# Two orders of work of a Perceiver kernel: maxima ahead of statistics, steps of one tiling joined, mask rows by transfers

**Profiler page.** One profiled execution on the slowest core, in us unless ns is written; L12 is line 12 of the kernel. 1 busy time (PEld: TensorE's weight loads), 2 busy tenths in 40 slices (PEclk: granted clock), 3 DMA queues, 4 the chain that ended last, 5 costly groups with the idle time before them and its releaser, 6 DMA issues. The chain is left out here.

```text
span 3733.4 us, 103978 instructions
## 1 busy us (share of the span) xinstructions
PE 3021.3 (81%) x36990; PEld 2577.0 (69%) x36990; DVE 2553.5 (68%) x7510; ACT 1931.4 (52%) x4178; POOL 788.9 (21%) x849
## 2 busy tenths in 40 slices
PE   3349999999999995666539999999999999944398
PEld 3338888888888884445427878888788888733266
DVE  5558888888888882676647777777777777646311
ACT  1136666666766662333215666666666666622121
POOL 0222333233332320000031221222122212100123
PEclk8669999999999996777659999999999999966599
DMA  2132323323232312000011111111111111031471
GB/s 63 47 90 79 84 80 82 84 79 83 79 85 81 84 36 70 12 23 23 12 45 38 41 42 41 40 44 40 40 41 44 40 40 43 18 121 56 153 206 23
DMA packets 246318, 226.61 MB, mean 61 GB/s; under 512 B 80068, under 2 KB 239077, under 8 KB 245680
## 3 DMA queue, kind: packets, MB, share of 16 engines
q1 hardware_dynamic: 232480, 208.39, 20.3%
q0 software_dynamic: 13328, 11.56, 1.0%
HBM read 187.00 MB, written 33.42 MB: 59 GB/s over the span
## 5 line engine op out<-in xcount | busy, mean ns | idle before, releaser
L1867 ACT ACTIVATE xb_P<-xb_sc 124x1024 f32<-124x1024 f32 (+1 forms) x416 | 405.6, 1023 | 426.8 <-PE xb_sc L1959 426.8
L2029 DVE CUSTOM_DVE_ANT_0 xb_junk<-xb_ring,xb_mbias 128x372 bf16<-128x372 f32 (+2 forms) x1024 | 526.0, 571 | 99.3 <-PE xb_ring L1936 95.0
L1936 PE MATMUL xb_ring<-xb_khi,xb_qhi 32*128 32x372 f32 (+2 forms) x1024 | 404.0, 439 | 45.7 <-DVE xb_kf L2014 16.8
L879 PE MATMUL xa_acc<-xa_raw,xa_P 124*128 124x193 f32 x1664 | 315.6, 330 | 7.2 <-ACT xa_P L754 7.2
L1959 PE MATMUL xb_sc<-xb_qs,xb_kf 32*124 32x128 f32 x6656 | 317.3, 271 | 0.0
L2014 DVE COPY xb_kf<-xb_ring 128x372 f32<-128x372 f32 (+2 forms) x256 | 138.6, 571 | 244.3 <-ACT xb_khi L1831 239.2
L1907 PE MATMUL xb_ring<-xb_xst,xb_whi 128*128 128x372 f32 (+2 forms) x768 | 262.8, 369 | 43.8 <-DVE xb_xst L2008 38.0
L1907 PE MATMUL xb_ring<-xb_whi,xb_xst 128*124 128x256 f32 (+1 forms) x1248 | 284.4, 291 | 3.1 <-DVE xb_maxes L2029 0.6
L1936 PEld LDWEIGHTS xb_ring<-xb_khi,xb_qhi 32*128 32x128 f32 x1024 | 180.7, 183 | 152.9 <-DVE xb_maxes L2029 57.7
L1959 PEld LDWEIGHTS xb_sc<-xb_qs,xb_kf 32*124 32x124 f32 x6656 | 282.7, 182 | 0.0
L879 PEld LDWEIGHTS xa_acc<-xa_raw,xa_P 124*128 124x128 f32 x1664 | 266.4, 189 | 18.5 <-ACT xa_P L754 12.4
(11 more groups left out here) (433 smaller groups left out, 7783.1 us busy)
## 6 DMA issues: line engine op xcount, KB each, us to landing
xa_raw<-in_ctx SPq DMA_DIRECT2D x64, 279.0 KB
ex_w<-in_W SPq DMA_DIRECT2D x16, 1024.0 KB, 11.5
xa_raw<-in_ctx SPq DMA_DIRECT2D x32, 372.0 KB
xa_xTr<-in_ctxT SPq DMA_DIRECT2D x64, 186.0 KB
xb_raw<-in_ctxT SPq DMA_DIRECT2D x64, 186.0 KB, 2.5
xa_xTr<-in_ctxT SPq DMA_DIRECT2D x32, 248.0 KB, 2.8
xb_raw<-in_ctxT SPq DMA_DIRECT2D x32, 248.0 KB
xa_mask<-in_mask SPq DMA_DIRECT2D x32, 200.1 KB
```

Of the source, the lines that this page charges most:

```text
L879: i = nc.tensor.matmul(acc[:, o, :], w, raw[0:KEYS, t3, t, :], start=t == 0 and o == 0, stop=t == NKT - 1, skip_group_check=True)
L1867: nc.scalar.activation(P[0:w, pbuf(t, p), :].rearrange("p (r n) -> p r n", r=4), sc[0:w, :, half], ACT.Exp).then_inc(sem("exped"), 1)
L1936: i = nc.tensor.matmul(bank[:, 0:w], qhi[r, p, o, 128 * s:128 * s + 128], khi[r, p, o, k0:k0 + w], start=True, stop=True)
L2029: v.tensor_tensor_reduce(out=junk[:, k, 0:w], in0=ring[f % 3][:, 0:w], in1=mbias[:, p, k0:k0 + w], scale=1.0, scalar=-3.0e38, op0=ALU.add, ...
```

**Old kernel.**

| | us |
|---|---|
| median of 3 runs (3730.59 to 3732.14) | 3732.11 |
| the profiled execution | 3735.25 |
| its span, first to last instruction | 3733.4 |
| TensorE matmul busy in the span | 3021.3 (81%) |
| VectorE busy | 2553.5 (68%) |
| ScalarE busy | 1931.4 (52%) |
| GpSimd busy | 788.9 (21%) |

**Task.**

```python
x = x + xattn0(ctx, layernorm(x), mask0)     # latent: 4 heads of 64, keys = layernorm(ctx) rows and the 64 latents
x = x + linear_attention(layernorm(x)); x = x + bit_linear_ffn(layernorm(x))
x = x + xattn1(layernorm(x), ctx, mask1)     # wide: 16 heads of 16, keys = ctx rows
x = x + laplacian_attention(layernorm(x)); x = x + routed_experts(layernorm(x))

q, k, v = split(x @ Wq), split(ctx @ Wk), split(ctx @ Wv)
scores = where(mask, q @ k.T * scale, -max)
out = softmax(scores) @ v
```

**Modification.** Latent stage: at the end of the round, Y of chunk 3 moves from ahead of B 6 to behind X 2, so that VectorE takes the maxima of A 3 and AL and joins them first; YA and YB of chunk 3 follow behind K 0 and RS 0.

Wide stage: a new order of the round, in which two B's stand side by side between two A's, or single A's between PV's, V's and K's. Its TensorE steps in order: V0 0; A 0, B 0, B 1, A 1; K 1, V1 0; A 2, B 2, B 3, A 3; PV 0; A 4; PV 1; A 5; PV 2, PV 3; A 6, B 4, B 5, A 7; K 2, V0 1; PV 4; A 8, B 6, B 7, A 9; K 3, F1; PV 5; B 8, A 10; V1 1; B 9, A 11; V0 2; A 12; PV 6 to 8; V1 2; A 13, B 10, B 11, A 14; V0 3; PV 9; A 15, B 12; PV 10; V1 3, K 0; PV 11, PV 12; M. That is 29 changes of tiling a round. The round's batch of each fill is now worked out from its place in the list. The four `augk` rows are copied from `mbias` by four transfers of SyncE's queue in step Q1 instead of computed by GpSimd.

```diff
@@ -464,9 +464,9 @@ latent_cross_attention
-                  ("B", 5), ("PV", 4), ("A", 2), ("Yn", 2), ("STn", 1), ("Xn", 1), ("KT", 3), ("YAn", 2), ("SEn", 1), ("YBn", 2), ("Yn", 3),
-                  ("B", 6), ("PV", 5), ("A", 3), ("AL", 0), ("STn", 2), ("Xn", 2), ("mred", 0), ("YAn", 3), ("SEn", 2), ("YBn", 3),
-                  ("Kn", 0), ("RSn", 0), ("PV", 6), ("M", 0), ("F0", 0)]
+                  ("B", 5), ("PV", 4), ("A", 2), ("Yn", 2), ("STn", 1), ("Xn", 1), ("KT", 3), ("YAn", 2), ("SEn", 1), ("YBn", 2),
+                  ("B", 6), ("PV", 5), ("A", 3), ("AL", 0), ("mred", 0), ("STn", 2), ("Xn", 2), ("Yn", 3), ("SEn", 2),
+                  ("Kn", 0), ("RSn", 0), ("YAn", 3), ("YBn", 3), ("PV", 6), ("M", 0), ("F0", 0)]
@@ -1608,32 +1608,39 @@ wide_cross_attention
-        ROUNDS = [("Ln", 0), ("Ln", 1), ("A", 0), ("B", 0), ("A", 1), ("B", 1), ("A", 2), ("X", 2), ("K", 1), ("F1", 0), ("PV", 0),
-                  ("A", 3), ("B", 2), ("A", 4), ("B", 3), ("S", 3), ("K", 2), ("V0", 0), ("F2", 0), ("Q2", 0), ("PV", 1), ("PV", 2),
-                  ("A", 5), ("B", 4), ("A", 6), ("B", 5), ("A", 7), ("X", 3), ("V1", 0), ("V0", 1), ("PV", 3), ("PV", 4),
-                  ("A", 8), ("B", 6), ("A", 9), ("B", 7), ("A", 10), ("Sn", 0), ("K", 3), ("V1", 1), ("Qn", 0), ("PV", 5), ("PV", 6),
-                  ("A", 11), ("B", 8), ("A", 12), ("B", 9), ("Xn", 0), ("Sn", 1), ("V0", 2), ("V1", 2), ("PV", 7), ("PV", 8),
-                  ("A", 13), ("B", 10), ("A", 14), ("B", 11), ("A", 15), ("Sn", 2), ("V0", 3), ("V1", 3), ("mred", 0), ("PV", 9), ("PV", 10),
-                  ("B", 12), ("Q1n", 0), ("Xn", 1), ("Kn", 0), ("M", 0), ("PV", 11), ("PV", 12), ("F0", 0)]
+        ROUNDS = [("Ln", 0), ("Ln", 1), ("V0", 0), ("X", 2), ("A", 0), ("B", 0), ("B", 1), ("A", 1), ("Q2", 0), ("K", 1), ("V1", 0),
+                  ("A", 2), ("B", 2), ("B", 3), ("S", 3), ("A", 3), ("PV", 0), ("A", 4), ("PV", 1), ("A", 5), ("PV", 2), ("PV", 3),
+                  ("A", 6), ("B", 4), ("B", 5), ("A", 7), ("X", 3), ("K", 2), ("Sn", 0), ("V0", 1), ("PV", 4), ("A", 8), ("B", 6),
+                  ("B", 7), ("A", 9), ("K", 3), ("F1", 0), ("PV", 5), ("B", 8), ("A", 10), ("V1", 1), ("B", 9), ("A", 11), ("V0", 2),
+                  ("Qn", 0), ("A", 12), ("F2", 0), ("PV", 6), ("PV", 7), ("PV", 8), ("V1", 2), ("A", 13), ("Sn", 1), ("B", 10), ("B", 11),
+                  ("A", 14), ("V0", 3), ("PV", 9), ("Xn", 0), ("A", 15), ("Sn", 2), ("B", 12), ("Xn", 1), ("mred", 0), ("PV", 10),
+                  ("V1", 3), ("Q1n", 0), ("Kn", 0), ("PV", 11), ("PV", 12), ("F0", 0), ("M", 0)]
...
-        for kind, c in ROUNDS[turn:] + ROUNDS[:turn]:
+        def behind(kind, n):
+
+            return (-2 if kind in OF_B else -3 if kind in ("F1", "F2") else 0 if kind in OF_NEXT else -1) + (n < turn)
+
+        for at in range(turn, turn + len(ROUNDS)):
+            kind, c = ROUNDS[at % len(ROUNDS)]
+            d = behind(kind, at % len(ROUNDS))
...
@@ -1752,9 +1759,17 @@ SyncE
                 if kind == "Q2" and not last:
                     sp.wait_ge(sem("qs"), nth(n, 1, 0))
                     wait_apart(sp)
-                    sp.wait_ge(sem("augk"), nth(n, 4, 3))
+                    sp.wait_ge(sem("mbias"), nth(n, 1, 0))
                     wait_apart(sp)
                     load_small(n + 1)
+                if kind == "Q1":
+                    sp.wait_ge(sem("mbias"), nth(n, 1, 0))
+                    if not (isinstance(n, int) and n < 2):
+                        wait_apart(sp)
+                        sp.wait_ge(sem("s_ps"), (n - 1) * NPAIR)
+                    wait_apart(sp)
+                    for r in range(4):
+                        sp.dma_start(augk[32 * r:32 * r + 1, p, :], mbias[32 * r:32 * r + 1, p, :]).then_inc(sem(f"augk{p}"), 16)
@@ -1794,16 +1809,6 @@ GpSimd
-                    pool.wait_ge(sem("mbias"), nth(n, 1, 0))
-                    if not (isinstance(n, int) and n < 2):
-                        pool.wait_ge(sem("s_ps"), (n - 1) * NPAIR)
-                    wait_apart(pool)
-                    for k in range(4):
-                        r = 32 * k
-                        nc.gpsimd.tensor_scalar(augk[r:r + 1, p, :], mask8[r:r + 1, :], -1.0, some[r:r + 1, 1:2], ALU.add, ALU.mult).then_inc(sem("augk"), 1)
-                        pool.wait_ge(sem("augk"), nth(n, 4, k))
-                        wait_apart(pool)
@@ -1947,7 +1952,7 @@ TensorE, B of tile 0
-                        pe.wait_ge(sem("augk"), nth(n, 4, 3))
+                        pe.wait_ge(sem(f"augk{p}"), 32 * n - 32 * p + 64)
```

More of the change, by code:

```diff
@@ L1623, in wide_cross_attention @@
         turn = ROUNDS.index(("Kn", 0))
-        for kind, c in ROUNDS[turn:] + ROUNDS[:turn]:
+        def behind(kind, n):
[3 more added lines that the diff above has]
+            d = behind(kind, at % len(ROUNDS))
             if kind in ("Kn", "K"):
-                FILLS += [(("K", c, o), "kf", 8, 2 * c + o, 0) for o in range(2)]
+                FILLS += [(("K", c, o), "kf", 8, 2 * c + o, d) for o in range(2)]
             elif kind == "V0":
-                FILLS += [(("V", c, 0), "val", 8, 2 * c, 0)]
+                FILLS += [(("V", c, 0), "val", 8, 2 * c, d)]
             elif kind == "V1":
-                FILLS += [(("V", c, 1), "val", 8, 2 * c + 1, 0)]
+                FILLS += [(("V", c, 1), "val", 8, 2 * c + 1, d)]
             elif kind == "A":
-                FILLS += [((kind, c, o), "maxed", 32, 2 * c + o, 0) for o in range(2)]
+                FILLS += [((kind, c, o), "maxed", 32, 2 * c + o, d) for o in range(2)]
             elif kind == "M":
-                FILLS += [((kind, c, 0), "augq", 1, 0, -1)]
+                FILLS += [((kind, c, 0), "augq", 1, 0, d)]
             elif kind == "F1":
-                FILLS += [((kind, c, 0), "lden", 1, 0, -2)]
+                FILLS += [((kind, c, 0), "lden", 1, 0, d)]
         while len(FILLS) % len(ring):
```

**Effect.** The edit saved 3.8% of the run time.

The changed kernel takes 3589.5 us (median of 4 runs, 3587.6 to 3592.7) where the kernel before takes 3732.1: a ratio of 0.962, interval 0.9603 to 0.9637. The profiled execution took 3592.7, its span is 3590.9.

The account below looks back on a forecast made before the run. Both stages were taken as paced by TensorE, which waits for VectorE's row maxima to free PSUM banks. Profiled 3735 - 37 (latent) - 59 (wide) = 3639, less 3 for the runs' median: 3636 us, range 3598 to 3700.

Parts of the forecast that it names:

- Latent order: Latent stage: Y 3 leaves the place ahead of A 3's maxima, K 0 starts earlier; 1.2 us a round, 37 us.
- Wide order: Wide stage: 5.3 us of waits removed, 1.8 added cost, 1.6 waits staying; net -1.9 us a round, 59 us.
- waits that stay: Wide stage: waits at K 1, A 4, A 5, A 8, K 0 and B 12 sum to 1.6 us a round (0.6 to 3.0).
- the price of the new stretches: Wide stage: shorter, more numerous A and B stretches take 12.7 to 13.7 us a round without waits, against 11.9 for the old.
- The second A: Wide stretches: the next A after a B adds some 0.06 us (0.11 for the wide chunk).
- the end on an A: Wide stage: leaving a stretch that ends on an A costs 0.36 to 0.46 us, ten times a round.
- all waits go: Rival, wide stage: all waits but 0.6 go and ends cost 0.36, -3.4 us a round, 3590; chance 0.08.
- Mask rows: Wide stage: four mask-row transfers on the SyncE queue cost 0; without cover 1.8 us a round.
- What they keep free: Wide stage, X 2 opening the round: mask rows left on GpSimd could cost VectorE up to 1 us a round.
- Drains: Rival, wide stage: ends on an A and new tiling switches cost more, +2.0 us a round, 3757; chance 0.08.
- The waits move on: Rival, wide stage: X 0, X 2, X 3 delay maxima or copies, 3.5 us of waits left, no gain, 3695; chance 0.17.
- Statistics come back: Rival, latent stage: Y 3 delays RS 0, so K T of chunk 0 waits longer by K 0's gain, 3673; chance 0.10.

Follow-up runs that it names:

- a_short: Changed kernel with the wide stage's row maxima over 64 columns and the exponent scaled to near zero (output not the reference's): 3547.2 us.
- b_short: Kernel before the change with the wide stage's row maxima over 64 columns and the exponent scaled to near zero (output not the reference's): 3626.4 us.
- u_collide: Changed kernel with GpSimd's mbias held back until VectorE has the maxima of A 14, so that it meets X 0: 3626.6 us, ratio 0.9723.
- p_mask: Kernel before, both old orders kept, with only the mask rows made by transfers: 3726.7 us, ratio 0.9989.
- p_gp: Changed kernel with the mask rows left on GpSimd: 3731.3 us, ratio 1.0005.
- v_lat2: Changed kernel, latent round with ST 3 ahead of PV 0, F1 ahead of K T 0 and SE 3 right behind ST 3: 3588.5 us, ratio 0.9617.
- v_lat: Changed kernel, latent round with ST 3 ahead of PV 0, F1 ahead of K T 0 and SE 3 behind R 1: 3668.4 us, ratio 0.9838.

**Why the prediction missed.**

*Latent order: right.* -1.24 a round in the trace and 36.0 us alone, for 1.2 and 37 forecast; K 0's idle is gone and Y 3 fits ahead of RS 0 with 0.16 to spare.

*Wide order: the sign and the sum of the waits that stay are right, the price of the new stretches is wrong.* The forecast was -1.9 a round; it is -3.3. The prediction took 16.8 us for the old stretches and 13.2 (12.7 to 13.7) for the new ones without waits, with 1.2 of the 1.6 of waits inside them: 14.4. Measured from the first A or B to the next step, medians over the batches; in the forecast an end on an A is 0.05 over its lower bound, half way, and each wait stands where the prediction put it:

| stretch | forecast, waits in | after | a_short |
|---|---|---|---|
| A 0 B 0 B 1 A 1 | 2.12 | 2.05 | 1.64 |
| A 2 B 2 B 3 A 3 | 1.92 | 1.82 | 2.06 |
| A 4 | 0.81 | 0.58 | 0.37 |
| A 5 | 0.51 | 0.49 | 0.36 |
| A 6 B 4 B 5 A 7 | 1.73 | 1.68 | 1.53 |
| A 8 B 6 B 7 A 9 | 1.98 | 1.71 | 1.53 |
| B 8 A 10, B 9 A 11 | 2.04 | 1.86 | 1.89 |
| A 12 | 0.41 | 0.36 | 0.36 |
| A 13 B 10 B 11 A 14 | 1.73 | 1.66 | 1.50 |
| A 15 B 12 | 1.16 | 0.90 | 0.91 |
| sum | 14.4 | 13.1 | 12.1 |

The old ones sum to 16.6 in the same measure. In a_short the second stretch holds a wait of 0.4 of its own (A 2 for the copies of K 1); without that the new stretches cost at most 11.7, not 13.2. This is the term that was mis-sized, in two places. The second A was priced at 0.06 (0.11 for the wide chunk), from stretches in which it waits for its bank; with its bank free it costs -0.08, behind a pair of B's (a_short) as behind a single one (b_short), some 0.8 over the five. And the end on an A was taken half way between 0.36 and 0.46, though the 0.46 was known to hold a bank's wait: without one it is 0.33 to 0.36 for 362 and 372 columns and 0.39 to 0.41 for 496, ten times some 0.06. Outside the stretches the round grew by 0.2 (3.5 less inside, 3.3 less in all) where the prediction's terms make 0.4: 0.5 for switches and 0.35 at K 0, less 0.46 ahead of A 3. Lower bounds that came from rows with waits in them made the range too narrow on the fast side: "all waits go", at 3590 and with a chance of 0.08, is what the time came to, but by luck: 1.2 to 1.6 of waits did stay, and a cheaper order made up for them.

*Waits that stay: 1.6 forecast; 1.4 in the stretches by the table (13.1 - 11.7) and 0.15 to 0.25 at K 0.* Single ones were off: B 12 waits for nothing (0.25 forecast), A 4 0.22 (0.4), K 0 less than the 0.35. What the prediction said of an mbias that still meets X 0, about 1 us more at K 0, is 1.31 in u_collide; it didn't say that the new list ends this meeting, which is worth 37 us in the new order.

*Mask rows: cost 0 is right, by p_mask in the old order, and in the new one the waits show no B 0 that waits for the rows. What they keep free was mis-sized:* up to 1 us at X 2, the prediction said; it is 4.8 a round, 3.5 through X 1 and mred and 1.3 through the clock behind M's wait. By p_gp the whole gain of the two lists hangs on the transfers. Had they been left out of the change, 3636 with that 1 us a round added (31 us) would have been 64 too low.

*Rivals.* Drains: no; every end without a wait is 0.06 to 0.08 below the modelled end of its last matmul, as before. The waits move on: not in the wide stage, as K 0 keeps up with X 0; it is what v_lat2 shows in the latent one. Statistics come back: no.

*Outside the rounds.* The prediction counted 31 rounds; the one ahead of them, without B's, gave 5.8 us more. The 31 rounds gave 98 in sum, as the last of them has no A's.

**What to carry to other kernels.**

Price a new order from rows in which nothing waits, such as a run with the suspected wait made short; a price read from the old order's own stretches carries the waits that are to go. Ask of every GpSimd instruction which VectorE work it will meet in the new order: a part of a change that is worth 2 us alone can be worth 140 beside the others, so it must be tried by leaving it out of the whole, too. A wait filled with other work is won only if the next engine in the loop has room. And look at the granted clock of the stretch behind a new wait: behind M's 3.0 us (p_gp) and K 2's 2.4 us (v_lat) it fell to 0.50 in most rounds and made the loss larger by 1.3 and 1.5 us in such a round, while behind K 0's 1.3 us (u_collide) the stage stayed at 1.00.

**What was not expected of the hardware.**

Four GpSimd instructions on one partition (1x1602, 1.6 to 1.7 us each) held VectorE to one instruction each: X 1 went from 1.62 to 4.60 us, and a product of 128x8 from 0.17 to 1.26, while maxima with one input in PSUM kept their 0.54. And a matmul of one strip of rows can start inside the last B's of a stretch, so that it adds little (0.06 for A 9 behind B 7, whose rows lie 0.02 to 0.11 apart).
